# Attention and gated network in one block: the last tail reordered, the network's first 21 products moved into it

## The diff under test

`attention` and `ffn` become one block. The network's buffers are laid over attention's in SBUF and PSUM by hand, so that four chunks of x and weight tiles 0 to 3 are loaded during the last sequence's attention. The direct inversion in the tail is replaced by the path that the other blocks use (sums copied, moved by a DMA, inverted, written to DRAM, spread by a DMA, multiplied on GpSimd). The tail gets a new order, and the network's first 21 products (of 528) run in it, in two PSUM slots; the rest follow in four.

```diff
 def attention_tail():
-    tail = [("pv", BLOCKS - 2, 1), ("sum", BLOCKS - 2), ("spread", BLOCKS - 1)] + [("wo", i) for i in range(4)]
-    tail += [("pv", BLOCKS - 1, 0), ("pv", BLOCKS - 1, 1), ("sum", BLOCKS - 1), ("x1t", 0), ("x1t", 1)]
-    for i in range(2, ST):
-        if i + 2 < ST:
-            tail.append(("wo", i + 2))
-        tail.append(("x1t", i))
-    return tail
+    last = BLOCKS - 1
...
+    def exponential(t):
+        return [("add", t), ("exp", t)] + ([("part", t)] if t else [])
+
+    return [("pv", last - 1, 1), ("sum", last - 1)] + [("residual", i) for i in range(4)] + [("spread", last)] + \
+        exponential(0) + exponential(1) + exponential(2) + [("invert", last - 1)] + exponential(3) + \
+        exponential(4) + ffn(0, 2) + exponential(5) + exponential(6) + exponential(7) + [("feats", last - 1)] + \
+        [("wo", 0), ("pv", last, 0), ("wo", 1), ("pv", last, 1), ("scale", 0), ("norm", 0), ("wo", 2),
+         ("scale", 1), ("norm", 1), ("wo", 3), ("x1t", 0), ("scale", 2), ("norm", 2), ("x1t", 1), ("sum", last)] + \
+        ffn(2, 6) + [("scale", 3), ("norm", 3), ("x1t", 2), ("x1t", 3), ("invert", last)] + ffn(6, 8) + \
+        [("residual", i) for i in range(4, ST)] + [("gate_sum", 0), ("silu", 0)] + ffn(8, 10) + \
+        [("feats", last), ("wo", 4), ("up_sum", 0), ("hidden", 0)] + ffn(10, 12) + [("wo", 5)] + ffn(12, 14) + \
+        [("scale", 4), ("norm", 4), ("wo", 6), ("scale", 5), ("norm", 5)] + ffn(14, 16) + [("x1t", 4), ("wo", 7),
+                       ("x1t", 5), ("scale", 6), ("norm", 6)] + ffn(16, 18) + \
+        [("scale", 7), ("norm", 7), ("x1t", 6)] + ffn(18, EARLY) + [("x1t", 7)]
...
+            def early_loads(G):
+                if G == 22:
+                    sp.wait_ge(general_done, last_place.done(("qk", PAIRS - 1, 3)))
+                    for n in range(2):
+                        sp.wait_ge(parts_stored[n], STORED + 32 * ST // 2)
+                if 22 <= G < 22 + KT:
+                    net.load_x(sp, 0, G - 22)
+                if G in (26, 27):
+                    net.load_w(sp, G - 26)
+                if G == 30:
+                    sp.wait_ge(values_done, (BATCH - 1) * (2 * BLOCKS) + (VALUES + 2 * (BLOCKS - 2)))
+                    net.load_w(sp, 2)
+                    net.load_w(sp, 3)
...
             stages(sp, program)
+            sp.wait_ge(values_done, BATCH * (2 * BLOCKS) + VALUES)
+            sp.wait_ge(part_sum_step, BATCH * (BLOCKS * MAXES) + SUMS)
+            for i in range(4, 9):
+                net.load_w(sp, i)
+            sp.wait_ge(general_done, last_place.done(("wo", ST - 1)))
...
-                if kind == "sum" and direct(ph, use[1]):
...
-                    nc.vector.reciprocal(recip[:], general_psum[:, bank, :]).then_inc(emptied[bank], 1)
...
-                    nc.vector.tensor_tensor(featsT[:, p, tok], general_psum[:, values, :], recip[:],
-                                            ALU.mult).then_inc(emptied[values], 1)
...
             stages(pe, program)
+            pe.wait_ge(add_done, BATCH * UNITS)
+            for n in range(2):
+                pe.wait_ge(emptied[n], last_place.base(first.turns[n], body.turns[n]) + last.turns[n])
+            for use in net.uses[EARLY:]:
+                net.tensor_step(pe, use)
...
-    ring = Ring(uses, SLOTS)
+    ring = Ring(uses, SLOTS, lambda n: n % 2 if n < EARLY else n % SLOTS)
```

More of the change, by code:

```diff
@@ L1 @@
+from collections import namedtuple
 from contextlib import ExitStack
@@ L59, with __init__ @@
 class Ring:
-    def __init__(self, uses, banks):
+    def __init__(self, uses, banks, bank_of=None):
+        bank_of = bank_of or (lambda n: n % banks)
         self.number = {u: n for n, u in enumerate(uses)}
-        self.bank = {u: n % banks for n, u in enumerate(uses)}
-        self.turn = {u: n // banks for n, u in enumerate(uses)}
+        self.bank = {u: bank_of(n) for n, u in enumerate(uses)}
+        self.turns = [0] * banks
+        self.turn = {}
+        for u in uses:
+            self.turn[u] = self.turns[self.bank[u]]
+            self.turns[self.bank[u]] += 1
         self.total = len(uses)
-        self.turns = [len(uses[k::banks]) for k in range(banks)]
 def attention_fillers(has_before, has_next):
@@ L450, in empty @@
                 return self.turn(use) + 1
+        last_place = Place(last, BATCH - 1, BATCH - 2)
         def stages(eng, program):
@@ L561, in program @@
                             load_residual(ph.b, i)
-                parts = 0
-                for i in range(ST if ph.tail else 0):
-                    store_x1(ph, i)
[L565 to L570, removed]
+                    if ph.tail:
+                        early_loads(G)
@@ new lines, in program @@
+                if ph.tail:
+                    last_stores()
+            def early_loads(G):
[11 more added lines that the diff above has]
+                    net.load_w(sp, 3)
@@ new lines, in last_stores @@
+            def last_stores():
+                ph, b = last_place, BATCH - 1
+                move_sums(ph, BLOCKS - 2)
+                spread_recip(ph, BLOCKS - 2)
+                for i in range(XN):
+                    store_x1(ph, i)
+                    load_residual(b, i + XN)
+                move_sums(ph, BLOCKS - 1)
+                store_parts(ph, 0)
+                store_parts(ph, 1)
+                spread_recip(ph, BLOCKS - 1)
+                store_parts(ph, 2)
+                store_parts(ph, 3)
+                for i in range(XN, ST):
+                    store_x1(ph, i)
+                for i in range(XN, ST):
@@ L571, in program @@
                     store_parts(ph, i)
             stages(sp, program)
+            sp.wait_ge(values_done, BATCH * (2 * BLOCKS) + VALUES)
[3 more added lines that the diff above has]
+            sp.wait_ge(general_done, last_place.done(("wo", ST - 1)))
+            sp.wait_ge(residual_ready, BATCH * ST)
+            for i in range(9, FI):
+                net.load_w(sp, i)
+            sp.wait_ge(feats_ready, BATCH * BLOCKS + FEATS)
@@ L648, in program @@
                         pool.wait_ge(rstd_ready, ph.b * 2 + 2)
[L649 to L658, removed]
+                for use in ph.tail:
+                    kind, n = use[0:2]
+                    if kind == "residual":
+                        add_residual(ph, n)
+                    if kind == "part":
+                        part_sums(ph, BLOCKS - 1, (n, ))
+                    if kind == "feats":
+                        scale_feats(ph, n)
+                    if kind == "scale":
+                        scale_of_x1(ph, n)
+                    if kind == "gate_sum":
+                        net.pool_gate_sum(pool, n)
+                    if kind == "up_sum":
+                        net.pool_up_sum(pool, n)
+                    if kind == "hidden":
+                        net.pool_hidden(pool, n)
+                    if kind == "ffn" and net.uses[n][1]:
+                        net.pool_step(pool, net.uses[n])
             stages(pool, program)
+            for use in net.uses[EARLY:]:
+                net.pool_step(pool, use)
+            net.pool_end(pool)
         @block.scalar
@@ L681, in copy_values @@
                 p, tok = place(c)
-                values, sums = ph.bank(("pv", c, 0)), ph.bank(("sum", c))
+                values = ph.bank(("pv", c, 0))
                 act.wait_ge(values_done, ph.b * (2 * BLOCKS) + (VALUES + 2 * c + 2))
@@ L685, in copy_values, with copy_sums @@
                                      ).then_inc(emptied[values], 1)
+            def copy_sums(ph, c):
+                sums = ph.bank(("sum", c))
                 act.wait_ge(general_done, ph.done(("sum", c)))
@@ L761, in program @@
                 for use in ph.tail:
[L762 to L769, removed]
-            stages(act, program)
+                    kind, n = use[0:2]
+                    if kind == "pv" and use[2]:
+                        copy_values(ph, n)
+                    if kind == "sum":
+                        copy_sums(ph, n)
+                    if kind == "exp":
+                        exponentials(ph, BLOCKS - 1, n)
+                    if kind == "norm":
+                        normalise_x1(ph, n)
+                    if kind == "x1t":
+                        high_x1(ph, n)
+                    if kind == "silu":
+                        net.act_silu(act, n)
+                    if kind == "ffn":
+                        if net.uses[n] == ("gate_up", 0, GROUPS):
+                            act.wait_ge(part_sum_step, (BATCH - 1) * (BLOCKS * MAXES) + (SUMS + (BLOCKS - 1) * MAXES))
+                        net.act_step(act, net.uses[n])
+            stages(act, program)
+            for use in net.uses[EARLY:]:
+                if use == ("y", 0, 0):
+                    for n in range(2):
+                        act.wait_ge(parts_stored[n], PARTS_STORED)
+                net.act_step(act, use)
         @block.vector
```

(192 more changed lines are left out.)

507 lines of the change are left out of this document (166 added, 341 removed).

## What the kernel has to compute

```python
# attention: 8 heads of 64
q, k, v = (to_heads(h(x) @ W + b) for W, b in ...)      # h = layernorm over the last axis
weights = softmax(einsum('bdsh,bdth->bdst', q, k) / SCALE)
x = x + (weights @ v) @ Wo + bo
# gated network, 1408 hidden features, 4-bit weights with a scale for each group of 128 inputs
h = layernorm(x)
gate, up = split(h @ (w_gu * scales).T)
y = (silu(gate) * up) @ (w_down * scales).T
x = x + y / sqrt(mean(y * y, -1) + 1e-6)
```

## Baseline

| What | Value |
|---|---|
| median of three runs | 1795.44 us (1794.34 to 1796.94) |
| time of the profiled execution | 1795.25 us |
| its span | 1793.5 us, mean granted clock 0.963 |
| TensorE matmul busy | 1633.9 us, 91% |
| VectorE busy | 1228.6 us, 69% |
| GpSimd busy | 1090.5 us, 61% |
| ScalarE busy | 980.9 us, 55% |
| share of DMA queues for hardware transfers | 18.9% of 16 engines |

### Its profile

How to read it: one execution, slowest core, us unless ns; L and a number is a source line. 1 busy time by engine, 2 the same in 40 slices (tenths; PEclk the granted TensorE clock), 3 DMA queues, 4 the chain that set the end, 5 groups by cost and what they waited for, 6 DMA issues and landing times. The chain is left out here.

```text
span 1793.5 us, 19905 instructions
## 1 busy us (share of the span) xinstructions
PE 1633.9 (91%) x6342; PEld 858.1 (48%) x6342; DVE 1228.6 (69%) x1278; ACT 980.9 (55%) x1119; POOL 1090.5 (61%) x571
## 2 busy tenths in 40 slices
PE   2999989998989999998999998864999999999996
PEld 2433333443433343333333333323787777777774
DVE  5268685666775556776556667732788788888886
ACT  2257674445766345676445667422555665666663
POOL 0036665554655455656456567641888798898893
PEclk8999999999999999999999999876999999999998
DMA  8201020023120012301002301118201013023022
GB/s 288 94 18 31 20 68 20 19 65 100 59 66 7 26 42 88 100 24 54 7 6 71 94 24 36 30 59 302 115 0 71 1 65 124 1 71 117 7 80 79
DMA packets 85061, 114.39 MB, mean 64 GB/s; under 512 B 12243, under 2 KB 45531, under 8 KB 84955
## 3 DMA queue, kind: packets, MB, share of 16 engines
q1 hardware_dynamic: 84954, 113.07, 18.9%
HBM read 70.59 MB, written 42.33 MB: 63 GB/s over the span
## 5 line engine op out<-in xcount | busy, mean ns | idle before, releaser
L593 POOL TENSOR_TENSOR part_sum<-part_sum,probs 128x1024 f32<-128x1024 f32 x192 | 453.8, 2364 | 240.5 <-ACT probs L702 227.7
L698 ACT ACTIVATE probs<-score_psum 128x1024 f32<-128x1024 f32 x256 | 249.5, 1023 | 273.9 <-PE score_psum L1048 271.9
L1455 PE MATMUL ffn_psum<-x_parts,w 128*128 128x512 f32 x1408 | 362.7, 398 | 21.5 <-DMA x_parts<-x_parts_scratch 16.6
L827 DVE TENSOR_TENSOR probs<-probs,max_psum 128x1024 f32<-128x1024 f32 x256 | 299.1, 1209 | 61.7 <-PE max_psum L1066 49.0
L1455 PEld LDWEIGHTS ffn_psum<-x_parts,w 128*128 128x128 f32 x1408 | 259.0, 189 | 103.7 <-DVE yT L1432 18.7
L816 DVE TENSOR_TENSOR run_max<-score_psum,run_max 128x1024 f32<-128x1024 f32 x192 | 234.6, 1222 | 96.8 <-ACT probs L698 89.4
L1048 PE MATMUL score_psum<-qT,kT 64*128 64x512 f32 x1024 | 268.0, 640 | 31.6 <-DVE run_max L816 27.8
L702 ACT ACTIVATE probs<-probs 128x1024 f32<-128x1024 f32 x256 | 262.1, 1060 | 57.5 <-DVE probs L827 54.2
L1004 PE MATMUL general_psum<-probs,v 128*64 128x512 f32 x1024 | 238.9, 609 | 14.1 <-DVE x_out L860 8.1
L589 POOL TENSOR_TENSOR part_sum<-probs 128x1024 f32<-128x1024 f32 x32 | 75.5, 2360 | 264.3 <-PE general_psum L1013 189.4
L1432 DVE SCALAR_TENSOR_TENSOR yT<-ffn_psum,consts,yT 128x1024 f32<-128x1024 f32 x160 | 203.4, 1275 | 0.0
(11 more groups left out here) (108 smaller groups left out, 1910.7 us busy)
## 6 DMA issues: line engine op xcount, KB each, us to landing
x_parts_scratch<-x_parts SPq DMA_DIRECT2D x64, 256.0 KB, 2.8
x_parts<-x_parts_scratch SPq DMA_DIRECT2D x16, 1024.0 KB, 6.9
x_in<-in_L_attn_x_dram SPq DMA_DIRECT2D x48, 256.0 KB, 2.8
ffn_values<-stage SPq DMA_DIRECT2D x33, 256.0 KB, 3.4
w<-ffn_values SPq DMA_DIRECT2D x11, 768.0 KB, 19.4
residual<-in_L_attn_x_dram SPq DMA_DIRECT2D x32, 256.0 KB, 3.2
x_scratch<-x_out SPq DMA_DIRECT2D x32, 256.0 KB, 2.6
residual<-x_scratch SPq DMA_DIRECT2D x32, 256.0 KB, 4.1
```

The costliest lines, as they stand in the source:

```text
L593: nc.gpsimd.tensor_tensor(part_sum[:], part_sum[:], probs[:, c % 2, t], ALU.add).then_inc(part_sum_step, 1)
L698: nc.scalar.activation(probs[:, c % 2, t], score_psum[:, g % 2], ACT.Copy).then_inc(raw_done, 1)
L827: nc.vector.tensor_tensor(probs[:, c % 2, t], probs[:, c % 2, t], max_psum[:], ALU.add).then_inc(add_done, 1)
L1455: last = nc.tensor.matmul(psum[:, bank, half, :], w[:, i, WHICH[m] * KT + k, :], x_parts[:, x_slot(n, k), part, half * NC:(half + 1) * NC] ...
```

## Expected

Nothing saturated: a tail of small steps, then a wait for the network's loads. Loads hidden, the new tail's summed steps bring the 84th matmul from 1265 to about 1243 us, 22 us gained: 1773.5 us, range 1763 to 1784.

## Measured

Change in run time: -0.82%.

| | median of four runs | profiled execution | its span |
|---|---|---|---|
| before, beside it | 1795.49 us | 1795.25 us | 1793.5 us |
| after | 1781.22 us (1780.30 to 1782.62) | 1780.30 us | 1778.5 us |

The ratio to the kernel before is 0.9918, 95% interval 0.9903 to 0.9934: 14.3 us faster by the medians.

What follows compares the result with a forecast made beforehand.

Steps and rivals of the forecast that it cites:

- Around the change nothing is saturated: Around the border of attention and network: the tail is a chain of small steps, then the network waits for its loads.
- the 84th matmul of the network: End of the first 21 network products of four: about 1265 us in the kernel before, about 1243 after.
- Block 7's partial sums: Tail, GpSimd: seven at 2.4 us each end near 1168 us, block 6's values multiplication after them near 1170.
- The low clock after the idle stretch: Tail, TensorE restarting after doing little: the first projection costs 3 us more than its 3.7 us.
- The sums of block 7: Tail: reached near 1200 us, after 22 us of projections and values product, 3 us low clock, some 4 for transposes.
- Three transfers of about 2.8 us with copy, inversion and multiplication take about 11 us: Tail, after block 7's sums: this path is hidden behind eight network products and ends at 1211 us.
- 32 us: Tail, 1211 to about 1243 us: four projections 15 us, eleven products about 11, last transposes and bank waits 5 to 6.
- From there both kernels have the same 507 products, so the change is worth the difference: Network after its 84th matmul: equal work remains, so the 22 us gained at that point is the whole gain.
- a tail at the low clock throughout: Slower case, TensorE in the tail: 30 us of projections doubled, values products too; with late weights 1802 us; slower 0.04.
- late weights stalling tiles 4 to 8: Slower case, network: later weight loads queue behind the last stores; with the low-clock tail 1802 us; slower 0.04.

## Looking back

### Why the prediction was right, and where its terms were off

The kernel went from 1795.5 to 1781.2 us, 14.3 us faster. The prediction was 1773.5 us with a range of 1763 to 1784: the direction and the range held, and the gain was too large by 7.7 us.

**The main cause of the gain is that the network's loads no longer stand between attention and the network.** With attention's old tail, no network products in it and the loads issued during attention, the kernel took 1783.3 us, a ratio of 0.9928 to the kernel before. With the same kernel and the loads late it took 1800.4 us, a ratio of 1.0016. That one difference is 15.8 us. In the trace TensorE's wait for the first chunk of x is 14.29 us before and 14.06 us with late loads; with early loads the first product waits 3.82 us, for the split of attention's last tile, and starts 10.2 us earlier than with late loads. By the 85th matmul that lead is 14.2 us.

**The new tail and the products moved into it almost cancel.** With early loads and no products in the tail, the new order gave a ratio of 1.0008 where the old order gave 0.9928: the new tail costs 14.4 us. Running 21 products in it gives back 16.2 us (1.0008 to 0.9918). Together they are worth 1.8 us, which is not separated from nothing, as the intervals of 0.9918 and 0.9928 overlap. Each of these sizes holds for this order of steps; products in the gaps of the old tail were not tried.

**Point by point**, by the prediction's own sum. It compared the moment of the network's 84th matmul (the last of the 21 products of four matmuls that moved into the tail): about 1265 us before and 1243 after, 22 us gained.

- "Around the change nothing is saturated": that does not fit the rows it rests on. From 1240 to 1260 us the DMA share of the kernel before is 1.02 at 417 and 420 GB/s, so the 16 engines are full while the network's x and weights come in. The sum does not use the sentence.
- In the kernel before, the 84th matmul of the network was put at 1265 us. VectorE starts to add that product up at 1267.1 us; 2.1 us off.
- Block 7's partial sums were to end near 1168 us and hold the first projection to 1170. They ended at 1168.5, and the projection started at 1169.9. It was read rightly as a term, and not recognised as a loss that the order makes: the multiplication of block 6's values had its operands earlier, and with it alone moved ahead of the last four partial sums the kernel took 1771.7 us, 11.0 us less by the ratios.
- The low clock after the idle stretch was to cost 3 us once. The first projection took 6.31 us against 3.70 for the next; right.
- The sums of block 7 were to be done near 1200 us. Their matmuls start at 1197.6 and their copy on ScalarE at 1198.8; right.
- "Three transfers of about 2.8 us with copy, inversion and multiplication take about 11 us": this is the term that was mis-sized. From the copy to the fifth projection it took 17.2 us. The transfers were counted, and not what stood ahead of the inversion in VectorE's program: reductions of network products and the splits of the third and fourth transposed tiles, the fourth behind a store that held its buffer. With the inversion alone moved ahead of these splits the path took 13.0 us in the trace; the time, 1778.2 us with a ratio of 0.9905, is not separated from the changed kernel's, so the wait is shown and its worth is not. The two moved together gave 1766.5 us, ratio 0.9833, 15.3 us under the changed kernel.
- From there to the 84th matmul 32 us were summed. It was 1216.0 to 1247.8; right, but the 32 us counted attention's last transposes too, and these come behind the 84th matmul.
- "From there both kernels have the same 507 products, so the change is worth the difference": this step was wrong. At the 84th matmul the lead was 19.2 us (VectorE adds it up at 1267.1 and 1247.9 us). At the 85th it was 16.4 us (1266.45 and 1250.08), because attention's last transposes and the wait for their split come between the 21st and the 22nd product, and at the last reduction of the third network tile 16.1 us (1274.0 and 1257.9). By the 43rd tile it was 12.8 us (1749.2 and 1736.5), as TensorE ran parts of the network a little slower; the cause of that is open. Some 2.2 us came back at the very end, where the kernel before ran part of its last transposes at the lower clock (32 records in 5.29 us against 3.68). That makes the 15.0 us between the two spans. The errors that made the gain smaller (4.8 us by the 84th matmul, 3.1 and 3.3 us behind it) outweigh those that made it larger (2.1 us for the 84th matmul of the kernel before, 2.2 at the end), and the measured time lies 3 us inside the slow end of the range.

The way in which it might have ended slower was a tail at the low clock throughout, with late weights stalling tiles 4 to 8. Neither came: the clock is 1.00 from 1180 to 1200 us, though lower again later (0.69 from 1210 to 1220), and no product waits for a weight tile from 1250 to 1300 us, although seven of them are issued only at 1250.8 us.

The multiplication behind the partial sums and the inversion behind the split are the same thing: a step whose operands are there, held by its place in an engine's program. The Trainium skill's page "PSUM — Partial Sum Buffer", section "Engine vs sequencer instructions", calls the queues of ScalarE, VectorE and GpSimd strict FIFO. By that rule a ready step waits behind an unready one, and the traces agree: when only the order changed, the first projection started at 1161.1 instead of 1169.9 us.

### What to carry to other kernels

When two stages are merged, run the early loads with the old order as one step and the new order as another; here the first was worth 15.8 us and the second next to nothing, and they look like one gain. In a sum for a chain that goes over several engines, count for each step what stands ahead of it in its engine's program, not only how long it takes and when its operands land. Where filler work is put in a gap, ask first what made the gap: here moving two steps in their engines' orders was worth about as much (15.3 us) as the 21 products that ran in the tail (16.2 us).

### What the runs showed that was not expected

In the one-block kernels TensorE runs the network slightly slower. These are windows of 50 us inside it, at full granted clock and with TensorE busy throughout (busy time and count of TensorE's matmuls, of its weight loads, of VectorE, ScalarE and GpSimd, then the granted clock, the DMA share and GB/s); first the kernel before:

```profile
1300.00:1350.00 50.00, 50.00 (x219) 40.50 (x218) 44.12 (x37) 29.26 (x28) 44.08 (x20) 1.00 0.00 0
```

the changed kernel:

```profile
1300.00:1350.00 50.00, 50.00 (x216) 40.39 (x215) 44.67 (x37) 28.72 (x28) 42.78 (x19) 1.00 0.11 41
```

and the one with the old tail and late loads:

```profile
1300.00:1350.00 50.00, 50.00 (x217) 40.45 (x216) 43.90 (x37) 28.66 (x27) 43.48 (x19) 1.00 0.00 0
```

It is 219 matmuls against 216 and 217, and some records can be missing from such a count. The starts of two groups of matmuls that lie twelve matmuls apart, with TensorE never idle between them, say it without counting; in the kernel before:

```profile
1276.12 0.39 PE L1465 MATMUL ffn_psum<-h_high,w 128*128 128x512 f32 x1
...
1278.84 0.39 PE L1465 MATMUL ffn_psum<-h_high,w 128*128 128x512 f32 x1
```

and in the changed kernel:

```profile
1260.08 0.39 PE L1590 MATMUL ffn_psum<-h_high,w 128*128 128x512 f32 x1
...
1262.88 0.39 PE L1590 MATMUL ffn_psum<-h_high,w 128*128 128x512 f32 x1
```

The twelve take 2.72 us before and 2.80 after (227 and 233 ns each). The tiles' own times, from one reduction of `up_b` to the next, say where it tells: tiles 5 to 11 take 11.1 to 11.2 and 10.9 us in turn in the kernel before, and 11.1 to 11.2 us each in the changed kernel and in the one with the old tail and late loads, while tiles 18 to 21 take 12.2 us each in all three. The lead of the changed kernel shrinks from 16.1 us at the third tile to 12.8 at the 43rd, and the kernel with the old tail and late loads, 0.3 us behind the kernel before at the third tile (1274.35 against 1274.03 us), is 3.6 behind at the 41st (1728.6 against 1724.9). The slower network is there without early loads, without the new tail and without products in it, so it comes with what these kernels share: the common block, the new places of the buffers, or a weight buffer split into one for each tile. Which of the three, and how, was not tried and stays open. The loss is of the size of the 2.9 us by which the kernel with late loads and the old tail was slower than the kernel before.
